# One-hots for sixteen tiles at a time: a ring of two large groups instead of three small ones in a graph kernel

## The chip, the cores and the metric

The kernel runs on one NeuronCore of a Trainium2 chip, as one program. The metric is the device time of one execution in microseconds. Three executions of the kernel before gave 4310.07, 4312.65 and 4320.18 us; the median is 4312.65 us. Engines are called PE (TensorE, matrix multiply), DVE (VectorE), ACT (ScalarE), POOL (GpSimd) and SP (SyncE, which issues most DMAs here).

## The reference, cut to what matters

The computation is four graph layers in a row over the same 206,250 edges (`src`, `dst`, `edge_weight`) and 6,250 nodes of 64 features, each followed by a residual add and a layer norm:

```python
edge_index = jnp.stack([src, dst])
x = _layernorm(x + _L0_gnn_ref(x, edge_index, ...))              # two graph convolutions
x = _layernorm(x + _L1_gnn_ref(x, edge_weight, src, dst, ...))   # two weighted means over neighbours
x = _layernorm(x + _L2_gnn_ref(x, src, dst, ...))                # degree-normalised sums
x = _layernorm(x + _L3_gnn_ref(x, edge_index, ...))              # a small network on each edge
```

Three of the four need sums of the form "for each destination node, add up rows of its sources": `jax.ops.segment_sum(x[src], dst, ...)`. The kernel turns those into dense matrix products. For this it first builds the matrix that counts (and one that weights) the edges between each source and each destination. The change is in that build alone.

## The kernel before, in words

**Tiles and windows.** Edges are sorted by destination. Two destinations (`W = 2`) make a window, and a window's edges lie in one tile of 128 slots, one slot per partition. There are `NWIN` = 3136 tiles, 64 for each of the 49 blocks of 128 destinations. 128 tiles, two blocks, are one chunk, the unit in which edges are fetched and prepared; there are 24.5 chunks.

**What the build does for a tile.** DVE makes a one-hot of each edge's source within its block (`hot_s`, 128 columns) and one of its source block and destination (`columns`, 98 columns, `CW`), and multiplies the latter by the three bf16 parts of the edge's weight (`products`, 3 x 98 columns). The 98 plain and 294 weighted columns together are `hot_c`. PE multiplies them: three matmuls for a tile (L889, L891, L892). Four tiles (`WG = 4`) are a PE group: they fill two PSUM banks, with two sets of banks in turn (`PSETS = 2`), and ACT copies each set out with two instructions (L784) into the block's lines `a_line` and `w_half`, which SP stores to HBM. A block is 16 PE groups.

**How DVE's work is cut.** `hots(o)` makes the one-hots of `OCT = 8` tiles with three instructions: L630 (`columns`, 8 x 98 elements a partition), L632 (`hot_s`, 8 x 128) and L635 (`products`, 8 x 294). There are 392 such calls. They write into a ring of `HOTS = 3` places; before it writes place `o % 3`, `hots(o)` waits at L628 until PE has built all groups of `hots(o - 3)`. PE waits at L882 for `hots_made`, which L635 raises.

**What else is on DVE's queue.** The loop at L687 puts other work behind certain calls, in program order: `find` (L568 to L571, once a chunk: where the edges of a later chunk begin), `shape` (L580 to L599, once a chunk, cuts fetched edges into numbers), `split` (L607 to L609, once a chunk), `first_table` (L648 to L652, fourteen in all, in the first chunk), and `take_sums` (L659, once a block; it reduces the sums of block b - 2 from PSUM bank 5 and raises `block_taken`; L667 and L668 follow in one of seven). `take_sums(b - 2)` stands where `at == 1`, that is behind the second call of `hots` of block b.

**What else is on PE's queue.** Behind group 1 of a block PE begins `conv_quad` for the block before: thirteen quads, one behind each of the groups 1 to 13, each with four matmuls against the node table (L863) into bank 5 and four that transpose (L870), which ACT copies out (L764). `conv_quad(b - 1, 0)` writes bank 5 anew, so it waits until DVE has taken the sums of block b - 2 (`block_taken`); in block 1 it waits instead for all fourteen tables (`x_ready`). PE does its queue in order: groups 2, 3 and so on of block b stand behind that wait. In three of seven blocks `count_sources` (49 small matmuls, L823) follows the conv_quad of group 2. `turn` (L812) transposes the next chunk's numbers ahead of group 12 of an even block. In the first 14 groups PE also turns and multiplies the node features (`turn_x`, `sum_x`, L839 and L849), in exchange with `first_table`.

After the build come the seven dense and gather stages; the diff leaves them alone but for the place of the small tile `buckets`, written by ACT and read by DVE at the build's end.

Of the kernel before, what the change touches and what calls it, by code (L numbers as in the profile page):

```python
# [6 lines left out]
F32, I32, BF16 = mybir.dt.float32, mybir.dt.int32, mybir.dt.bfloat16  # L7
# [5 lines left out]
P = 128  # L13
N_NODES, N_EDGES, D = 6250, 206250, 64
BLOCKS = -(-N_NODES // P)
# [29 lines left out]
NWIN = BLOCKS * WPB  # L45
WCH = -(-NWIN // P)
CW = BLOCKS * W
WG, OCT = 4, 8
GROUPS_W = NWIN // WG
OCTS, PER_OCT = NWIN // OCT, OCT // WG  # L50
CHUNK_OCTS, OCTS_B = P // OCT, WPB // OCT
PER_CHUNK, PER_BLOCK = P // WG, WPB // WG
HOTS, PSETS, FETCHES = 3, 2, 3
WRONGS = WCH * P * P - N_EDGES
X3 = 3 * D
LINE = BLOCKS * P
# [21 lines left out]
S_BLOCKS = [b for b in range(BLOCKS) if b % PER_BANK < SORTED]  # L78
# [77 lines left out]
def build(nc, x_in, src_in, dst_in, w_in, edges_in, firsts_in, mats_in, rows_in, qb_in, e2b_in, out):  # L156
    from contextlib import ExitStack
    ctx = ExitStack()
    with ctx:
        def tensors_of(scope):  # L160
            return lambda name, shape, dt=F32: scope.enter_context(nc.sbuf_tensor(name, shape, dt))
# [27 lines left out]
        sb = tensors_of(ctx)  # L189
# [29 lines left out]
        sb = tensors_of(shared)  # L219
        tab = sb("tab", [P, 2, BLOCKS * X3 // 2])  # L220
# [5 lines left out]
        with scope:  # L226
            sb = tensors_of(scope)
            firsts = sb("firsts", [P, COLS], I32)
            below = sb("below", [P, COLS])
            win_iota = sb("win_iota", [P, WCH])  # L230
            win_first = sb("win_first", [P, WCH])
            iota_s = sb("iota_s", [P, P], BF16)
            iota_c = sb("iota_c", [P, CW], BF16)
            before_first = sb("before_first", [P, WCH])
            row_of = sb("row_of", [P, WCH, 2], I32)
            fetch = sb("fetch", [P, FETCHES, 2, 3, P], I32)
            half_dst = sb("half_dst", [P, P], I32)
            mask = sb("mask", [P, P], I32)
            bits = sb("bits", [P, 4, P], I32)
            wrong = sb("wrong", [P, P])  # L240
            target = sb("target", [P, P])
            weight_of = sb("weight_of", [P, W, P])
            shape_w = sb("shape_w", [P, 2, 2, P])

            nums = sb("nums", [P, 2, 2, P, 2], BF16)
            weights = sb("weights", [P, 2, P, 3, 2], BF16)
            weight_w = sb("weight_w", [P, 2, P])
            left_w = sb("left_w", [P, P])
            hot_s = sb("hot_s", [P, HOTS, OCT, P], BF16)
            a_line = sb("a_line", [P, 2, LINE], BF16)  # L250
            w_half = sb("w_half", [P, 2, LINE // 2])
            at_runs = sb("at_runs", [P, 2, AT_RUNS[0][1] * QUAD * P], BF16)
            wrong_sum = sb("wrong_sum", [P, 4])
            by_source = sb("by_source", [P, 2, BLOCKS], BF16)
            buckets = sb("buckets", [P, len(S_BLOCKS), BLOCKS])

        hot_c = tab[:, 1, :].bitcast(BF16).rearrange("p (s o k c) -> p s o k c", s=HOTS, o=OCT, k=4)


        scope = ExitStack()  # L260
        with scope:
            sb = tensors_of(scope)
# [75 lines left out]
        with scope:  # L338
            sb = tensors_of(scope)
# [50 lines left out]
        def bank(k):  # L390
            return acc[:, k * BANK:(k + 1) * BANK]
# [170 lines left out]
        def vector_build(dve):  # L562
# [3 lines left out]
            def find(c):  # L566

                step(v.tensor_scalar(below[:, :], firsts[:, :], win_first[:, c:c + 1], None, ALU.is_lt, ALU.add,  # L568
                                     accum_out=before_first[:, c:c + 1]))
                v.tensor_scalar(row_of[:, c, 0:1], before_first[:, c:c + 1], -1.0, 0.0, ALU.add, ALU.max)  # L570
                v.tensor_scalar(row_of[:, c, 1:2], before_first[:, c:c + 1], 1.0, None, ALU.max)\  # L571
                    .then_inc(rows_found, 1)
# [29 lines left out]
            def split(c):  # L602

                parts, w = weights[:, c % 2, :, :, :], weight_w[:, c % 2, :]
                left = left_w[:, :].unsqueeze(2).to_broadcast([P, P, 2])
                dve.wait_ge(chunk_laid, c + 1)
                step(v.tensor_tensor(left_w[:, :], w, parts[:, :, 0, 0], ALU.subtract))  # L607
                step(v.tensor_copy(parts[:, :, 1, :], left))
                step(v.tensor_tensor(parts[:, :, 2, :], left, parts[:, :, 1, :], ALU.subtract))  # L609

            def spread(number, columns):

                return number.unsqueeze(2).to_broadcast([P, OCT, columns // 2, 2])

            def paired(t):
                return t.rearrange("p a (n two) -> p a n two", two=2)

            def ramp(iota, columns):
                return iota.rearrange("p (n two) -> p n two", two=2).unsqueeze(1)\
                    .to_broadcast([P, OCT, columns // 2, 2])  # L620

            def hots(o):

                c, at = o // CHUNK_OCTS, o % CHUNK_OCTS * OCT
                low2, column2 = (nums[:, c % 2, k, at:at + OCT, :] for k in range(2))
                parts = weights[:, c % 2, at:at + OCT, :, :]
                if o >= HOTS:
                    dve.wait_ge(group_built, (o - HOTS + 1) * PER_OCT)  # L628
                columns, products = hot_c[:, o % HOTS, :, 0, :], hot_c[:, o % HOTS, :, 1:, :]
                v.tensor_tensor(paired(columns), ramp(iota_c[:, :], CW), spread(column2, CW), ALU.is_equal)\  # L630
                    .then_inc(columns_made, 1)
                v.tensor_tensor(paired(hot_s[:, o % HOTS, :, :]), ramp(iota_s[:, :], P), spread(low2, P),  # L632
                                ALU.is_equal)
                dve.wait_ge(columns_made, o + 1)
                v.tensor_tensor(products.rearrange("p o k (n two) -> p o k n two", two=2),  # L635
                                paired(columns).unsqueeze(2).to_broadcast([P, OCT, 3, CW // 2, 2]),
                                parts.unsqueeze(3).to_broadcast([P, OCT, 3, CW // 2, 2]),
                                ALU.mult).then_inc(hots_made, 1)
# [48 lines left out]
            for o in range(OCTS):  # L687
                c, k = divmod(o, CHUNK_OCTS)
                hots(o)
                if k == 1 and c + 3 < WCH:  # L690
                    find(c + 3)
                if k == 3 and c + 1 < WCH:
                    shape(c + 1)
                if k == 13 and c + 1 < WCH:
                    split(c + 1)
                for x_c in (2 * (o - 3), 2 * (o - 3) + 1):
                    if 0 <= x_c < CHUNKS:
                        first_table(x_c)
                b, at = divmod(o, OCTS_B)
                if at == 1 and b >= 2:  # L700
                    take_sums(b - 2)
# [98 lines left out]
        def tensor_build(pe):  # L800
# [77 lines left out]
            for g in range(GROUPS_W):  # L878
                c, i = divmod(g, PER_CHUNK)
                if i == 12 and c + 1 < WCH:  # L880
                    turn(c + 1, sum(b < g // PER_BLOCK for b in S_BLOCKS))
                pe.wait_ge(hots_made, g // PER_OCT + 1)  # L882
                if g >= PSETS:
                    pe.wait_ge(group_laid, g - PSETS + 1)
                for k in range(WG):
                    to = bank(g % PSETS * 2 + k // 2)[:, (k % 2) * BANK // 2:(k % 2) * BANK // 2 + 2 * CW]
                    o, j = g // PER_OCT % HOTS, g % PER_OCT * WG + k
                    s, cols = hot_s[:, o, j, :], hot_c[:, o, j]
                    mm(to, s, cols[:, 0:2, :].rearrange("p a n -> p (a n)"), start=k % 2 == 0, stop=True,  # L889
                       skip_group_check=True)  # L890
                    mm(to[:, CW:], s, cols[:, 2, :], start=False, stop=True, skip_group_check=True)  # L891
                    last = mm(to[:, CW:], s, cols[:, 3, :], start=False, stop=True, skip_group_check=True)  # L892
                last.then_inc(group_built, 1)
                if g < CHUNKS:
                    turn_x(g)
                if 0 <= g - 2 < CHUNKS:
                    sum_x(g - 2)
                b, at = divmod(g, PER_BLOCK)
                if b >= 1 and 1 <= at <= QUADS:
                    conv_quad(b - 1, at - 1)  # L900
                if b - 1 in S_BLOCKS and at == COUNTED_AT:
                    count_sources(S_BLOCKS.index(b - 1), c + 1 + (i >= 12))
                if b - 1 in S_BLOCKS and at == BUCKETS_AT:
                    sum_buckets(S_BLOCKS.index(b - 1), c + 1 + (i >= 12))
# [1889 lines left out]
```

## Time and profile before

| | |
|---|---|
| three executions | 4310.07, 4312.65, 4320.18 us (median 4312.65) |
| the profiled execution | 4315.21 us, its span 4313.4 us, mean granted PE clock 0.921 of full |
| instructions | 90312 |
| busy over the whole span | PE 84%, PEld 63%, DVE 69%, ACT 39%, POOL 43% |

The page cuts the span into 40 slices of 108 us. The build fills the first eleven:

```profile
PE   7888888898887778888477786798889999999997
PEld 6888888888876653333222332598666666666665
DVE  8999999999877752444444444244667767777676
ACT  4888888888878840000000000000222222222222
PEclk9999999999989989998688887799999999999998
```

Each digit is the busy share of a slice in tenths; PEclk is the granted TensorE clock in tenths. PEld is the weight load, which overlaps PE. In the rows further down, a row of the timeline gives start (us from the span's beginning), duration in us, engine, line, operation, operands, how many instructions were merged, and in brackets the idle time of the engine before it and what ended that. A DVE instruction's duration overlaps the next one's start: the time from start to start is the rate, not the duration.

### The profile page before, as it was taken

The numbers are of one execution on the slowest core, as the hardware profiler recorded it, in microseconds if no ns is written. First come the engines' busy times: TensorE is split into PE (matmuls) and PEld (weight loads), VectorE is DVE, ScalarE is ACT, GpSimd is POOL, SyncE is SP. The second block draws the span as 40 slices with busy tenths as digits, with TensorE's granted clock in tenths as the row PEclk, the third lists the DMA queues.
The fourth block names the chain that finished last, engine by engine and source line by source line (L and its number), as shares of the span: only waits on it lengthen the run. The fifth ranks groups of instructions, "written<-read, shape, count | busy, mean of one in ns | idle before, by whom it ended". The sixth has DMA issues, their size and how long they took to land.

```text
span 4313.4 us, 90312 instructions
## 1 busy us (share of the span) xinstructions
PE 3622.9 (84%) x36043; PEld 2714.0 (63%) x36044; DVE 2969.4 (69%) x5334; ACT 1680.0 (39%) x5041; POOL 1864.6 (43%) x1803
## 2 busy tenths in 40 slices
PE   7888888898887778888477786798889999999997
PEld 6888888888876653333222332598666666666665
DVE  8999999999877752444444444244667767777676
ACT  4888888888878840000000000000222222222222
POOL 1000000000000001577777777700777777777775
PEclk9999999999989989998688887799999999999998
DMA  3777777777866679999699999796444444444444
GB/s 145 290 288 293 296 277 293 280 294 288 314 213 228 225 252 380 334 287 288 157 260 260 285 257 294 180 390 233 116 118 121 118 120 119 122 117 120 116 124 93
DMA packets 431793, 969.03 MB, mean 225 GB/s; under 512 B 80335, under 2 KB 356585, under 8 KB 406025
## 3 DMA queue, kind: packets, MB, share of 16 engines
q1 hardware_dynamic: 371497, 899.18, 61.7%
q0 software_dynamic: 59872, 64.00, 7.9%
q8 instruction: 291, 4.77, 0.4%
q14 instruction: 133, 1.09, 0.1%
HBM read 641.05 MB, written 321.95 MB: 223 GB/s over the span
## 4 chain that ended last, share of the span: by engine, by line
POOL 29%; DVE 27%; PE 22%; issue 11%; ACT 8%; DMA 3%; POOLq 0%; DVEq 0%; ACTq 0%; SPq 0%
POOL recs_d L1955 16%; POOL e_rows L1979 13%; DVE tab L635 10%; ACT stream L2011 6%; DVE hot_s L632 5%; PE acc L2613 4%; DVE tab L630 4%; PE acc L2674 3%; PE acc L2685 2%; PE acc L2642 2%; PE acc L2580 2%; PE acc L2649 1%; PE acc L991 1%; PE acc L2660 1%; DMA stream<-w_d 1%
## 5 line engine op out<-in xcount | busy, mean ns | idle before, releaser
L1979 POOL DMA_INDIRECT e_rows<-parts_d,e_gidx x980 | 963.1, 983 | 505.0 <-issue 294.1
L1955 POOL DMA_INDIRECT recs_d<-recs,places_i x735 | 798.6, 1087 | 223.9 <-issue 223.9
L2580 PE MATMUL acc<-stream,tab 128*64 128x512 f32 (+1 forms) x2548 | 666.6, 619 | 59.0 <-DMA stream<-w_d 57.5
L889 PE MATMUL acc<-tab,hot_s 128*128 128x196 bf16 x3136 | 619.8, 249 | 68.2 <-DVE tab L635 31.5
L891 PE MATMUL acc<-tab,hot_s 128*128 128x98 bf16 x3136 | 585.4, 210 | 5.4 <-issue 5.4
L892 PE MATMUL acc<-tab,hot_s 128*128 128x98 bf16 x3136 | 584.3, 210 | 2.3 <-issue 2.3
L635 DVE TENSOR_TENSOR tab<-tab,weights 128x2352 bf16<-128x2352 bf16 x392 | 540.3, 1378 | 0.0
L784 ACT CAST a_line<-acc 128x392 bf16<-128x392 f32 x784 | 472.1, 602 | 125.7 <-PE acc L892 109.8
L2580 PEld LDWEIGHTS acc<-stream,tab 128*64 128x64 f32 x2548 | 203.1, 148 | 445.6 <-issue 378.0
L557 POOL DMA_INDIRECT fetch<-edges_in,row_of x50 | 67.0, 1341 | 956.7 <-DVE row_of L571 948.8
L784 ACT COPY w_half<-acc 128x392 f32<-128x392 f32 x784 | 474.8, 606 | 0.0
L764 ACT CAST at_runs<-acc 128x512 bf16<-128x512 f32 (+1 forms) x637 | 434.2, 682 | 47.1 <-PE acc L870 46.9
L2049 ACT ACTIVATE e_h<-acc 128x512 f32<-128x512 f32 x287 | 171.2, 597 | 632.2 <-PE acc L2660 349.0
L2332 DVE SCALAR_TENSOR_TENSOR e_left<-acc,e_msg 128x448 f32<-128x448 f32 (+1 forms) x287 | 180.7, 630 | 316.2 <-ACT e_msg L2057 315.8
L2674 PE MATMUL acc<-e_pair,e_h 128*128 128x128 f32 x2296 | 390.7, 305 | 0.0
L2674 PEld LDWEIGHTS acc<-e_pair,e_h 128*128 128x128 f32 x2296 | 314.4, 199 | 95.3 <-issue 66.2
L889 PEld LDWEIGHTS acc<-tab,hot_s 128*128 128x128 bf16 x3136 | 310.5, 99 | 95.9 <-issue 55.4
L863 PE MATMUL acc<-tab,a_line 128*128 128x192 bf16 x2401 | 308.1, 249 | 53.7 <-DVE sums_d L659 44.3
L1967 POOL DMA_INDIRECT d_fetch<-edges_in,d_row_of x28 | 34.9, 1247 | 731.8 <-DVE d_row_of L2224 595.1
L892 PEld LDWEIGHTS acc<-tab,hot_s 128*128 128x128 bf16 x3136 | 312.6, 100 | 6.6 <-issue 5.4
L891 PEld LDWEIGHTS acc<-tab,hot_s 128*128 128x128 bf16 x3136 | 305.3, 97 | 5.7 <-issue 5.4
L2011 ACT ACTIVATE stream<-stream 128x128 bf16<-128x128 bf16 x980 | 286.1, 296 | 0.0
(284 smaller groups left out, 6797.5 us busy)
## 6 DMA issues: line engine op xcount, KB each, us to landing
stream<-w_d SPq DMA_DIRECT2D x168, 1792.0 KB, 21.1
w_d<-w_half SPq DMA_DIRECT2D x98, 1568.0 KB, 9.4
a_d<-a_line SPq DMA_DIRECT2D x49, 1568.0 KB, 5.8
stream<-a_d SPq DMA_DIRECT2D x49, 1568.0 KB, 6.8
stream<-at_d SPq DMA_DIRECT2D x84, 896.0 KB, 16.5
e_lowT<-recs_d SPq DMA_DIRECT2D x126, 448.0 KB
at_d<-at_runs SPq DMA_DIRECT2D x49, 896.0 KB, 4.1
at_d<-at_runs SPq DMA_DIRECT2D x49, 640.0 KB
```

What stands on the lines that cost most here:

```text
L635: v.tensor_tensor(products.rearrange("p o k (n two) -> p o k n two", two=2), paired(columns).unsqueeze(2).to_broadcast([P, OCT, 3, CW // 2 ...
L764: nc.scalar.copy(at_runs[:, run, (t - first) * QUAD * P:(t - first) * QUAD * P + cols], bank(6 + m % 2)[:, 0:cols]).then_inc(at_laid, 1)
L784: ins = nc.scalar.copy(to, of[:, :, m])
L863: last = mm(bank(5)[:, 0:X3], line[:, s * P:(s + 1) * P], x3(0)[:, s, :], start=s == 0, stop=s == BLOCKS - 1)
L889: mm(to, s, cols[:, 0:2, :].rearrange("p a n -> p (a n)"), start=k % 2 == 0, stop=True, skip_group_check=True)
L891: mm(to[:, CW:], s, cols[:, 2, :], start=False, stop=True, skip_group_check=True)
L892: last = mm(to[:, CW:], s, cols[:, 3, :], start=False, stop=True, skip_group_check=True)
L1955: pool.indirect_dma_start(recs_d, bass.IndirectOffsetOnAxis(places_i[:, i % 2, t:t + 1], 0), recs[:, i * TPB + t, :], None, bounds_check=S ...
L1979: pool.indirect_dma_start(e_rows[:, i % GRING, t, :], None, parts_d, bass.IndirectOffsetOnAxis(e_gidx[:, i * EG + t:i * EG + t + 1], 0)).t ...
L2011: ins = nc.scalar.activation(junk[:, n % 2, at:at + P], counts_of(n % STREAMS)[:, s * P:(s + 1) * P], ACT.Copy, accum_out=deg_b[:, n % 2, ...
L2580: last = mm(to[s % 2 * D:(s % 2 + 1) * D], table[:, s, :], wide_pieces[:, i % WIDE_SLOTS, 0:cols, :, d * P // 2:(d + 1) * P // 2], start=s ...
L2674: last = mm(to[:, 2 * k * D:2 * k * D + width], e_h[0:width, n % 2, k * P:(k + 1) * P], e2_pair[0:width, 0:width], start=False, stop=True, ...
```

## The change

`OCT` becomes 16 and `HOTS` becomes 2. So `hots` is called 196 times, each call makes the one-hots of 16 tiles with the same three instructions at twice their size, and the ring holds 2 x 16 = 32 tiles where it held 3 x 8 = 24. Since 2 x 16 tiles of `hot_c` no longer fit into the half of `tab` that held the ring, the odd place gets a tile of its own, and `buckets` moves into what is left of `tab`. The calls after which `shape` and `split` stand are renumbered (behind 48 and 112 tiles of the chunk, where it was 32 and 112; `find` now follows 32 tiles instead of 16). `first_table` is called in fours instead of twos. `take_sums` stays behind call number 1 of its block, which now stands for 32 tiles instead of 16.

```diff
-WG, OCT = 4, 8
+WG, OCT = 4, 16
...
-HOTS, PSETS, FETCHES = 3, 2, 3
+HOTS, PSETS, FETCHES = 2, 2, 3
...
-            buckets = sb("buckets", [P, len(S_BLOCKS), BLOCKS])
-
-        hot_c = tab[:, 1, :].bitcast(BF16).rearrange("p (s o k c) -> p s o k c", s=HOTS, o=OCT, k=4)
+            hot_c_odd = sb("hot_c_odd", [P, OCT, 4, CW], BF16)
+
+        even = OCT * 4 * CW // 2
+        hot_c = [tab[:, 1, 0:even].bitcast(BF16).rearrange("p (o k c) -> p o k c", o=OCT, k=4), hot_c_odd]
+        buckets = tab[:, 1, even:even + len(S_BLOCKS) * BLOCKS].rearrange("p (i b) -> p i b", i=len(S_BLOCKS))
...
-                columns, products = hot_c[:, o % HOTS, :, 0, :], hot_c[:, o % HOTS, :, 1:, :]
+                columns, products = hot_c[o % HOTS][:, :, 0, :], hot_c[o % HOTS][:, :, 1:, :]
...
-                if k == 3 and c + 1 < WCH:
+                if k == 2 and c + 1 < WCH:
                     shape(c + 1)
-                if k == 13 and c + 1 < WCH:
+                if k == 6 and c + 1 < WCH:
                     split(c + 1)
-                for x_c in (2 * (o - 3), 2 * (o - 3) + 1):
+                for x_c in range(4 * (o - 2), 4 * (o - 1)):
                     if 0 <= x_c < CHUNKS:
                         first_table(x_c)
...
-                    s, cols = hot_s[:, o, j, :], hot_c[:, o, j]
+                    s, cols = hot_s[:, o, j, :], hot_c[o][:, j]
```

## Rows read from the trace of the kernel before

**Rows 1.** Windows view, the build on all engines: length, busy time and instructions, clock, DMA.
```profile
20.60:1167.30 1146.70, 1014.11 (x15460) 972.01 (x15461) 1126.15 (x1897) 973.03 (x2310) 61.22 (x44) 0.97 0.72 278
```

**Rows 2.** Groups by line and form, the three instructions of `hots`: busy us, mean ns.
```profile
L635 DVE TENSOR_TENSOR tab<-tab,weights 128x2352 bf16<-128x2352 bf16 x392 | 540.3, 1378 | 0.0
L632 DVE TENSOR_TENSOR hot_s<-iota_s,nums 128x1024 bf16<-128x1024 bf16 x392 | 269.0, 686 | 0.0
L630 DVE TENSOR_TENSOR tab<-iota_c,nums 128x784 bf16<-128x784 bf16 x392 | 221.0, 564 | 11.0 <-PE acc L892 9.0
```

**Rows 3.** Timeline of DVE, first third of an even block.
```profile
372.69 1.89 DVE L568 TENSOR_SCALAR_CACHE_REDUCE below<-firsts,win_first 128x1612 f32<-128x1612 int32 x1
...
374.76 0.35 DVE L659 TENSOR_REDUCE sums_d<-acc 128x64 f32<-128x192 f32 x1
375.02 0.56 DVE L630 TENSOR_TENSOR tab<-iota_c,nums 128x784 bf16<-128x784 bf16 x1
375.50 0.69 DVE L632 TENSOR_TENSOR hot_s<-iota_s,nums 128x1024 bf16<-128x1024 bf16 x1
376.10 1.38 DVE L635 TENSOR_TENSOR tab<-tab,weights 128x2352 bf16<-128x2352 bf16 x1
377.39 0.56 DVE L630 TENSOR_TENSOR tab<-iota_c,nums 128x784 bf16<-128x784 bf16 x1
...
379.76 0.22 DVE L580 TENSOR_SCALAR half_dst<-fetch 128x128 int32<-128x128 int32 x1
...
383.30 0.56 DVE L630 TENSOR_TENSOR tab<-iota_c,nums 128x784 bf16<-128x784 bf16 x1
```

**Rows 4.** Timeline of DVE, `split` in the odd block that follows.
```profile
408.50 0.33 DVE L607 TENSOR_TENSOR left_w<-weight_w,weights 128x128 f32<-128x128 f32 x1
...
409.65 0.57 DVE L630 TENSOR_TENSOR tab<-iota_c,nums 128x784 bf16<-128x784 bf16 x1
```

**Rows 5.** Waits of DVE and of PE in the build: us in total, times, longest.
```profile
DVE tab L630 <- PE acc L892: 9.0, 9, 2.1
...
PE acc L863 <- DVE sums_d L659: 44.3, 37, 2.7
```

**Rows 6.** Timeline of PE at full clock: a quad, a group, the next quad.
```profile
620.06 0.49 PE L863 MATMUL acc<-tab,a_line 128*128 128x192 bf16 x4
...
620.61 0.25 PE L889 MATMUL acc<-tab,hot_s 128*128 128x196 bf16 x1
...
621.32 0.49 PE L863 MATMUL acc<-tab,a_line 128*128 128x192 bf16 x4
```

**Rows 7.** Timeline of PE behind two waits for `take_sums`, the second at 557 us.
```profile
375.25 0.80 PE L863 MATMUL acc<-tab,a_line 128*128 128x192 bf16 x4 [2.73 <-DVE sums_d L659]
...
377.58 0.84 PE L863 MATMUL acc<-tab,a_line 128*128 128x192 bf16 x4
...
557.45 0.49 PE L863 MATMUL acc<-tab,a_line 128*128 128x192 bf16 x4 [2.70 <-DVE sums_d L659]
```

**Rows 8.** Windows view of PE alone: length, busy, granted clock, DMA share, GB/s.
```profile
333.40:374.20 40.80, 36.49 (x560) 1.00 0.74 282
374.40:381.00 6.60, 5.75 (x48) 0.50 1.07 397
558.60:565.30 6.70, 6.70 (x97) 0.50 0.90 315
...
1022.90:1026.10 3.20, 3.20 (x31) 0.50 1.06 439
```

**Rows 9.** Timeline: last matmul of a group, then the DVE instruction that waited for it.
```profile
82.53 0.21 PE L892 MATMUL acc<-tab,hot_s 128*128 128x98 bf16 x1
82.77 0.57 DVE L630 TENSOR_TENSOR tab<-iota_c,nums 128x784 bf16<-128x784 bf16 x1 [0.90 <-PE acc L892]
```

**Rows 10.** Timeline of PE: `count_sources`, and a wait for `first_table` in the first chunk.
```profile
605.79 1.37 PE L823 MATMUL acc<-ones_bf,a_line 128*128 128x1 bf16 x49
37.86 1.13 PE L849 MATMUL acc<-mats,xT 64*128 64x128 f32 x8 [2.67 <-DVEq L654]
```

## The prediction, made before the changed kernel ran

> **What bounds the kernel now.** I read the windows view over the build first. From the first to the last `hots` 1146.7 us pass, and DVE is busy for 1126.2 of them, 98% [rows 1]. PE is busy 1014 and ACT 973 us: both have slack on average, but only 12 to 15%. The rest of the kernel is not touched, so the change is worth what it does to these 1146.7 us. The groups by line say what DVE does there: the three instructions of `hots` hold 1030 us of its busy time [rows 2]. The waits come next: DVE waited for PE to free a place of the ring 9 times, 9.0 us in all [rows 5]. So a ring of three places of 8 tiles hides nearly everything that PE does irregularly. PE waited 37 times for `take_sums`, up to 2.7 us [rows 5]. In the kernel before this costs nothing, because DVE has work ahead of it. It is the wait that I follow below.
>
> **Part 1: half as many, twice as large instructions.** The timeline gives starts: L630 at 375.02, L632 at 375.50, L635 at 376.10, the next L630 at 377.39 [rows 3]. So one call takes 0.48 + 0.60 + 1.29 = 2.37 us. Between 1024 and 2352 elements the time grows by 0.69 us, 0.52 ns an element. This leaves 0.48 - 0.41 = 0.07 us fixed for L630, and the same 0.07 for the other two. 196 calls fall away, with 3 x 0.07 us each: 196 x 0.21 = 41 us, taken as 40. A call for 16 tiles then takes 2 x 2.37 - 0.21 = 4.53 us. The bounds: 0, if large instructions don't run at that slope, and 92 us, if the whole fixed part of the durations went. The durations have a fixed part of 686 - 1024 x 0.52 = 153 ns [rows 2]; start to start has 70, since the next instruction begins some 0.08 us before the end of the one before (375.02 + 0.56 against 375.50) [rows 3]. I take 40, as starts are what adds up.
>
> The Trainium skill (VectorE: DVE Perf Modes, the section on the TRN2 errata) says that operations on SBUF data pay a fixed extra latency for each instruction, measured as about 150 cycles, so that a large tile pays once what small ones pay each time. The duration in rows 2 agrees with its figure, the starts in rows 3 show that half of it is already overlapped. By the rule's full figure the saving would be 92 us.
>
> **Part 2: the ring.** Before, `hots(o)` waited for `hots(o - 3)`; now it waits for `hots(o - 2)`, all four of its PE groups. What matters is the order of three things in a block. PE, behind group 1, stands before the first conv_quad until DVE has done `take_sums`. That stands on DVE's queue behind the second `hots` of the block. The third `hots` waits until groups 0 to 3 are built, and groups 2 and 3 are queued on PE behind that first quad. So in each block DVE finishes the second `hots` and `take_sums`, and only then may PE begin what the third `hots` needs. Before, groups 2 and 3 belonged to the second call, and were needed only three calls later.
>
> I walk through an even block, from the moment at which its first `hots` is done. DVE: the second `hots` 4.53, `find` 2.07 (372.69 to 374.76), `take_sums` 0.26 (374.76 to 375.02) [rows 3]: free at 6.86. PE: groups 0 and 1 take 0.71 each (620.61 to 621.32) [rows 6] and it then waits from about 1.5. It starts the quad 0.23 us after DVE is through (375.25 against 375.02) [rows 3, 7], at 7.09, having waited 5.6 us. A quad and a group take 1.26 us at full clock (620.06 to 621.32) [rows 6]. Group 3 is built after two such pairs and the 0.2 us of the last matmul: 2.72, at 9.81; DVE starts 0.03 us behind (82.74 to 82.77) [rows 9], at 9.84. **DVE stands 2.98 us.** In an odd block there is no `find`: PE waits 3.5 instead of 5.6 us, and DVE stands the same 2.98.
>
> What is late next: at full clock PE needs 4 x 1.26 = 5.04 us for the four groups of a middle call, against 4.53 on DVE. In an even block `shape` (379.76 to 383.30, 3.54 us) [rows 3] covers the 0.5 us; in an odd one `split` (408.50 to 409.65, 1.15 us) [rows 4] does, and the last call of a block has two groups without a quad. I allow 2 us in the whole build, between 0 and 12 (0.5 us in each odd block). `shape` and `split` stay ahead of what reads them (group 12's `turn`; the next chunk), so moving them costs nothing; ACT's `lay` and the stores of `w_half` have the time in which PE waits.
>
> The stall is in blocks 2 to 48, and in block 1, where the same quad waits for the last two tables, now behind the second `hots` too: 48 x 2.98 = 143 us. In 21 blocks `count_sources` stands between groups 2 and 3: 21 x 1.37 = 29 us [rows 10]. The 9 us of DVE's waits before [rows 5] are of the kind that now falls into these; I subtract them. The first chunk: tables come in fours, and `sum_x` on PE has to go to and fro with them; PE waited 2.67 us for one such pair before [rows 10]. I take 5 us, between 0 and 12. The tail after the last `hots` has four groups in place of two: 1 us, as two of 0.71 with little beside them.
>
> **Part 3: PE's clock.** The rows show what waits of this length do. Behind one of 2.73 us PE worked at the lower level, 1.2 GHz: the clock granted from 374.4 to 381.0 is 0.50 [rows 7, 8], and a quad and a group took 2.33 us (375.25 to 377.58) [rows 7] instead of 1.26. Behind one of 2.70 us the quad still ran at 2.4 GHz (0.49 for the four), and the lower level came 1.1 us later, for 6.7 us [rows 7, 8]. From 330 to 1026 us there are ten such stretches, of 3.2 to 6.7 us, the shortest full-speed time between two of them 40.8 us (333.4 to 374.2) [rows 8]. At the low level the stall is 0.23 + 2 x 2.33 + 0.28 + 0.03 = 5.2 us: 2.2 more. The waits now are 3.5 and 5.6 us in every block, and a chunk of two blocks will last some 50 us. I take one such stretch a chunk, as the full-speed times of 40.8 us and more suggest, and 1.6 us for each, between the 2.2 of a stretch that covers the whole stall and about 1 of a short one that begins within it: 25 x 1.6 = 40 us. Bounds: 0, and 48 x 2.2 = 106 us.
>
> **The sum.** -40 (instructions) + 143 (stall) + 29 (counts) + 40 (clock) + 5 + 1 (ends) + 2 (odd blocks) - 9 (waits of before) = +171 us. On the profiled execution's own 4315.21 us this gives 4486; the median of the runs is 2.6 us lower, which gives 4484 us.
>
> **The rivals.**
> A. The forecast, 4484 us: a stall in each block, the low clock about once a chunk.
> B. The same stall with the clock hardly falling, 171 - 40 = +131: 4444 us. For it: most of the 37 waits before left the stall's work at full clock. Against it: the waits grow from 2.7 to 3.5 and 5.6 us.
> C. The low clock covers every stall: +171 - 40 + 106 = +237, 4550 us. For it: two waits of 3.5 us and more. Against it: full-speed times of 40.8 us and more between stretches [rows 8]. The Trainium skill (TensorE: Matmul & The Clock Gate, the section on HAM oscillation) describes bursts of matmuls with waits between them in which each burst starts cold; rows 7 bear this out for one wait of two.
> D. The other side: faster. The stall doesn't bind, because groups 2 and 3 are built while DVE still has work. That needs a stall below (40 - 5 - 1) / 48 = 0.7 us a block instead of 2.98, thus work of over 2.2 us on DVE between `take_sums` and the third `hots`. With no stall at all it is -40 + 6 = -34, 4279 us. I see none in the queue: `shape` stands behind the third call, not ahead of it.
> E. The large instructions save nothing, +40: 4524 us. Nothing in the starts speaks for it.
> F. The fixed part of the durations goes in full, 92 instead of 40: 4432 us. The overlapping starts speak against it.
>
> **How the numbers follow.** A 0.60, B 0.16, C 0.10, D 0.05, E 0.05, F 0.04. The predicted time is A's, 4484 us. A's own bounds, with the ends of its small terms, are 4455 to 4515. The range reaches to B and F and to C, leaving out D and the outer part of B and C: 4430 to 4555 us. Measurements of this kernel can tell about 0.2%, 9 us, from no change. Faster by more than that is D, less the part of it in which some stall eats the gain: 0.04; within: 0.01; slower: 0.95.
>
> **What would show it right or wrong.** In the profile after: L635 with 196 instructions of about 2.6 us, starts 4.53 us apart where DVE is free; DVE waiting for PE's L892 about 48 times, near 3 us each at full clock and up to 5.2 (4.4 to 6.6 with a count), in all some 220 us at L630; PE waiting for L659 about 47 times, 3.5 and 5.6 us in turn; DVE's busy share in the build down from 98% to near 83%; more stretches of low PEclk, about one each 50 us; the build ending near 1340 instead of 1167 us, and nothing changed behind it. Wrong would be a chain in which L630 seldom waits (D), or a mean length of the stalls well off 3 us, which would mean that PE's queue is not what I read.

## The result: slower by 4.9%, and the profile after

The changed kernel takes 4526.42 us in the median (4516.94 to 4545.18, four runs) against 4314.21 us before. The ratio is 1.0492, with a 95% interval from 1.046 to 1.0524. The forecast was slower, 4484 us, range 4430 to 4555. The sign, the mechanism and the range held; the size was 42 us short.

The page of the changed kernel, engine totals and the forty slices (of 113 us each, the build fills twelve):

```profile
span 4514.7 us, 89724 instructions
...
PE 3659.3 (81%) x36043; PEld 2760.0 (61%) x36044; DVE 2934.0 (65%) x4746; ACT 1687.7 (37%) x5041; POOL 1844.2 (41%) x1803
...
DVE  7888788788887776244434444434567677677776
...
PEclk8999899899898998999869888889899999999999
```

DVE has 35 us less of busy time than before and yet the span is 201 us longer. The windows view shows that all of it is in the build (length; busy and count of PE, PEld, DVE, ACT, POOL; clock; DMA share; GB/s), which answers to [rows 1]:

```profile
20.50:1373.50 1353.00, 1070.39 (x15434) 1026.12 (x15435) 1090.67 (x1309) 978.83 (x2307) 41.57 (x44) 0.91 0.60 235
```

1146.7 us became 1353.0, +206; what lies behind the build became 5 us shorter. DVE is busy for 81% of the build instead of 98%. The waits of the build, DVE's and PE's, answer to [rows 5]:

```profile
DVE tab L632 <- PE acc L894: 237.5, 58, 6.5
DVE hot_c_odd L632 <- PE acc L894: 9.3, 19, 1.9
DVE tab L650 <- PE acc L851: 4.8, 4, 2.1
DVE sums_d L661 <- PE acc L865: 3.0, 1, 3.0
...
PE acc L865 <- DVE sums_d L661: 194.7, 47, 5.2
```

DVE's 9 us of waiting at the first instruction of `hots` (L632 now) became 246.8 us. PE waited in all 47 blocks from 2 on for `take_sums` (L661), 5.2 and 3.3 us in turn (3.1 in the last three even ones). Here is one even block on DVE, which answers to [rows 3]:

```profile
384.92 2.60 DVE L637 TENSOR_TENSOR hot_c_odd<-hot_c_odd,weights 128x4704 bf16<-128x4704 bf16 x1
387.44 1.88 DVE L570 TENSOR_SCALAR_CACHE_REDUCE below<-firsts,win_first 128x1612 f32<-128x1612 int32 x1
...
389.50 0.35 DVE L661 TENSOR_REDUCE sums_d<-acc 128x64 f32<-128x192 f32 x1
394.63 0.98 DVE L632 TENSOR_TENSOR tab<-iota_c,nums 128x1568 bf16<-128x1568 bf16 x1 [4.79 <-PE acc L894]
395.52 1.22 DVE L634 TENSOR_TENSOR hot_s<-iota_s,nums 128x2048 bf16<-128x2048 bf16 x1
396.66 2.60 DVE L637 TENSOR_TENSOR tab<-tab,weights 128x4704 bf16<-128x4704 bf16 x1
```

The second call ends, `find` and `take_sums` follow at once, and then DVE stands 4.79 us before the third call. Here is the same stretch on PE, and then the clock around it (length, busy, granted clock, DMA share, GB/s):

```profile
389.99 0.80 PE L865 MATMUL acc<-tab,a_line 128*128 128x192 bf16 x4 [5.19 <-DVE sums_d L661]
...
392.32 0.84 PE L865 MATMUL acc<-tab,a_line 128*128 128x192 bf16 x4
...
394.39 0.21 PE L894 MATMUL acc<-tab,hot_s 128*128 128x98 bf16 x1
...
394.43 0.49 PE L865 MATMUL acc<-tab,a_line 128*128 128x192 bf16 x4
```
```profile
387.40:394.00 6.60, 4.01 (x34) 0.50 0.94 373
394.30:417.90 23.60, 18.09 (x279) 1.00 0.55 214
418.10:421.30 3.20, 3.20 (x29) 0.50 0.89 376
```

The low stretch begins at 387.3 us, while PE idles. PE had idled 5.19 us, began at 1.2 GHz, needed 2.33 us for a quad and a group as in [rows 7], and built the last tile of group 3 at 394.60. DVE starts 0.03 us later. Behind the shorter wait of an odd block at 2.4 GHz the stall is 2.85 us:

```profile
255.96 0.49 PE L865 MATMUL acc<-tab,a_line 128*128 128x192 bf16 x4 [3.32 <-DVE sums_d L661]
```
```profile
258.66 0.98 DVE L632 TENSOR_TENSOR tab<-iota_c,nums 128x1568 bf16<-128x1568 bf16 x1 [2.85 <-PE acc L894]
```

### The profile page after: what moved, and what is told of

The parts are those of the page before. It is cut to its first block, busy times and chain, and to the rows that moved or that the text cites. A ratio compares the mean times of both kernels' runs of the same rounds, so it can differ in the third digit from the quotient of the medians.

```text
span 4514.7 us, 89724 instructions
## 1 busy us (share of the span) xinstructions
PE 3659.3 (81%) x36043; PEld 2760.0 (61%) x36044; DVE 2934.0 (65%) x4746; ACT 1687.7 (37%) x5041; POOL 1844.2 (41%) x1803
## 4 chain that ended last, share of the span: by engine, by line
POOL 29%; PE 24%; DVE 23%; issue 11%; ACT 11%; DMA 2%; POOLq 0%; DVEq 0%; ACTq 0%; SPq 0%
POOL recs_d L1957 15%; POOL e_rows L1981 13%; ACT stream L2013 6%; DVE hot_c_odd L637 5%; PE acc L2615 4%; DVE tab L637 4%; DVE hot_s L634 4%; PE acc L2676 3%; DVE hot_c_odd L632 2%; PE acc L2582 2%; ACT at_runs L766 2%; PE acc L2644 2%; PE acc L2687 2%; PE acc L891 2%; PE acc L865 2%
## 5 line engine op out<-in xcount | busy, mean ns | idle before, releaser
L2582 PE MATMUL acc<-stream,tab 128*64 128x512 f32 (+1 forms) x2548 | 652.8, 609 | 19.4 <-DMA stream<-w_d 17.6
L559 POOL DMA_INDIRECT fetch<-edges_in,row_of x50 | 47.4, 949 | 1153.7 <-DVE row_of L573 1145.8
L865 PE MATMUL acc<-tab,a_line 128*128 128x192 bf16 x2401 | 331.3, 262 | 201.9 <-DVE sums_d L661 194.7
L891 PE MATMUL acc<-tab,hot_s 128*128 128x196 bf16 x1568 | 337.8, 265 | 22.1 <-DVE tab L637 16.9
L891 PE MATMUL acc<-hot_c_odd,hot_s 128*128 128x196 bf16 x1568 | 307.6, 248 | 49.0 <-DVE hot_c_odd L637 30.8
L865 PEld LDWEIGHTS acc<-tab,a_line 128*128 128x128 bf16 x2401 | 202.5, 104 | 210.1 <-issue 206.8
L893 PE MATMUL acc<-tab,hot_s 128*128 128x98 bf16 x1568 | 313.5, 220 | 0.0
L894 PE MATMUL acc<-tab,hot_s 128*128 128x98 bf16 x1568 | 311.6, 219 | 0.0
L893 PE MATMUL acc<-hot_c_odd,hot_s 128*128 128x98 bf16 x1568 | 290.9, 209 | 0.5 <-issue 0.4
L894 PE MATMUL acc<-hot_c_odd,hot_s 128*128 128x98 bf16 x1568 | 290.2, 209 | 0.0
L2013 ACT ACTIVATE stream<-stream 128x128 bf16<-128x128 bf16 x980 | 286.1, 297 | 0.0
```

The source lines that it names most:

```text
L865: last = mm(bank(5)[:, 0:X3], line[:, s * P:(s + 1) * P], x3(0)[:, s, :], start=s == 0, stop=s == BLOCKS - 1)
L2013: ins = nc.scalar.activation(junk[:, n % 2, at:at + P], counts_of(n % STREAMS)[:, s * P:(s + 1) * P], ACT.Copy, accum_out=deg_b[:, n % 2, ...
L2582: last = mm(to[s % 2 * D:(s % 2 + 1) * D], table[:, s, :], wide_pieces[:, i % WIDE_SLOTS, 0:cols, :, d * P // 2:(d + 1) * P // 2], start=s ...
```

## The experiments

The theory: the stall is made by an order. The third call needs groups 2 and 3, these stand on PE behind the first quad, this waits for `take_sums`, and that stands on DVE behind the second call, which is twice as long now. The low clock behind PE's wait makes the stall longer. Rivals: the ring, two places of sixteen tiles, is too shallow for PE's rate; or the low clock has no part in it. Each experiment's ratio is to runs of the kernel before on the same chip. On those chips that kernel took some 1% longer (medians 4358.45 and 4356.63 us), so ratios and the length of the build are compared, not times across chips. `after_again` is the changed kernel once more, on the chip of the later runs.

| run | ratio, 95% interval | build, us | DVE's waits at the first instruction of `hots`, us |
|---|---|---|---|
| before | 1 | 1146.7 | 9 |
| changed kernel | 1.0492 (1.046 to 1.0524) | 1353.0 | 247 |
| after_again | 1.0482 (1.045 to 1.0515) | 1358.9 | 251 |
| take_early | 1.0002 (0.9975 to 1.0028) | 1147.2 | 40 |
| tables_early | 0.9975 (0.9951 to 1.0000) | 1125.7 | 20 |
| quads_later | 1.0149 (1.012 to 1.0177) | 1212.8 | 104 |
| before_take_late | 1.0635 (1.0579 to 1.0692) | 1433.7 | 278 |
| small_ring_two | 1.027 (1.0209 to 1.0331) | 1271.6 | 119 |
| keep_busy | 1.0331 (1.0263 to 1.04) | 1280.7 | 172 |
| half_busy | 1.0357 (1.0319 to 1.0394) | 1299.0 | 191 |

The build is counted from the first start of `hots` to the end of its last instruction, in the profiled execution.

**take_early: the order undone on DVE.**

```diff
                 b, at = divmod(o, OCTS_B)
-                if at == 1 and b >= 2:
+                if at == 0 and b >= 2:
                     take_sums(b - 2)
```

> The changed kernel with one edit: take_sums stands behind the first call of hots of its block instead of the second. Theory (the stall comes from the order take_sums, first quad, groups 2 and 3, third call): PE no longer waits behind group 1, DVE's waits at the first instruction of hots fall from 247 us to under 60, low-clock stretches of PE become rarer (under 15), and the time is the one before less most of the 40 us of the fewer instructions: 4280 to 4320 us. Rival (a ring of two places of 16 is too shallow in itself, since PE needs 5.04 us for four groups with quads and DVE 4.53 for a call): the waits move to the other calls, and the time stays above 4400 us.

The ratio is 1.0002, so one digit takes back the whole 4.9%. PE's wait for `take_sums` is gone, and the waits of the build are:

```profile
DVE tab L632 <- PE acc L894: 24.3, 25, 6.5
DVE hot_c_odd L632 <- PE acc L894: 16.1, 26, 1.9
...
PE acc L891 <- DVE hot_c_odd L637: 41.2, 21, 2.2
```

PE now waits for DVE's one-hots again, as in the kernel before. The ring of two large places is thus deep enough, if nothing in the queues crosses it: the rival falls. There are 12 stretches of low clock from 55 us to the end of the build, where the changed kernel had 45. The saving of 40 us does not show: DVE waits 31 us more than before at `hots`, and 7 us at the first tables.

**tables_early: the rest of it.** In take_early 16 of the 40 us of waits at `hots` stood in the first two blocks, where the tables come in fours (the expectation has 20 of 41).

```diff
-                for x_c in range(4 * (o - 2), 4 * (o - 1)):
+                for x_c in range(4 * o - 6, 4 * o - 2):
...
-                if at == 1 and b >= 2:
+                if at == 0 and b >= 2:
```

> The changed kernel with take_sums behind the first call of its block, and the fourteen first tables one call earlier (two behind the second call, then four behind each of the next three). In the kernel with take_sums alone moved, 20 of the 41 us of waits stood in blocks 0 and 1. Theory: these fall to under 8 us, the build is 10 to 20 us shorter than before, ratio to the kernel before 0.995 to 0.998. Rival (the tables' exchange with PE costs the same wherever it stands): ratio 1.000.

The waits at `hots` fell to 20 us, under 1 us of it in the first two blocks, and the build is 21 us shorter than before, just over what was expected; but the time is only 11 us better, with an interval that reaches 1.0000. This kernel is the fastest of all here, if it is faster at all. What is known of the other 10 us stands in the last section.

**quads_later: the order undone on PE.** The quads move behind groups 3 to 15, so groups 2 and 3 no longer stand behind the one that waits. `take_sums` stays where the change has it.

```diff
-                if b >= 1 and 1 <= at <= QUADS:
-                    conv_quad(b - 1, at - 1)
+                if b >= 1 and 3 <= at <= QUADS + 2:
+                    conv_quad(b - 1, at - 3)
...
-                if b >= 1 and 1 <= i <= QUADS:
-                    lay_turned(b - 1, i - 1)
+                if b >= 1 and 3 <= i <= QUADS + 2:
+                    lay_turned(b - 1, i - 3)
```

> The changed kernel with the thirteen quads of a block behind groups 3 to 15 instead of 1 to 13, on PE and on ACT; take_sums stays behind the second call. Theory (groups 2 and 3 stand behind the first quad, which waits for take_sums): groups 0 to 3 are now built before that wait, so the 47 stalls of 3 to 6 us at the third call vanish, although PE still waits some 2 and 4 us in each block; DVE waits at most 100 us in all, mostly a few tenths at the fourth call, and the ratio to the kernel before is 1.00 to 1.02. Rival (DVE's stall is PE's rate behind a ring of large calls, whatever the order): ratio above 1.035.

The ratio is 1.0149. The stalls at the third call shrank from 231 us in 48 blocks to 55 us in 35. From the other side too, what matters is what is queued behind the wait. The 104 us of waits that are left are slightly over the 100 I had allowed. I also expected PE to wait some 2 and 4 us for `take_sums` in each block still; it waited 9 times, 12.0 us in all. PE now does a quad behind each of the last thirteen groups of a block, and a new wait shows: PE for ACT's copies, 122.6 us in 136 times instead of 17.9 us in 54.

```profile
PE acc L891 <- ACT w_half L786: 122.6, 136, 3.0
...
DVE tab L632 <- PE acc L894: 76.7, 57, 3.9
DVE hot_c_odd L632 <- PE acc L894: 27.2, 57, 2.1
```

**before_take_late: the same order with small calls and three places.**

```diff
-                if at == 1 and b >= 2:
+                if at == 3 and b >= 2:
```

(in the kernel before, calls of 8 tiles: `take_sums` behind 32 tiles, as the change has it)

> The kernel before (calls of 8 tiles, ring of three) with one edit: take_sums stands behind the fourth call of its block, thus behind 32 tiles as in the changed kernel. Theory (position against PE's queue is the cause): the fifth call waits for groups 2 and 3, which are queued behind the first quad; about 48 stalls of 3 to 5 us come although calls are small and the ring has three places, DVE waits 150 to 280 us in all, and the time is 4490 to 4560 us. Rival (the large calls or the ring of two are needed for the stall): it stays within 20 us of 4314.

The stall comes, without any large instruction and with the ring of three. An even block on DVE:

```profile
404.69 0.35 DVE L659 TENSOR_REDUCE sums_d<-acc 128x64 f32<-128x192 f32 x1
409.94 0.57 DVE L630 TENSOR_TENSOR tab<-iota_c,nums 128x784 bf16<-128x784 bf16 x1 [4.91 <-PE acc L892]
```

There are 48 such stalls at the fifth call, 5.0 us in the mean, 240 us, and 278 us of waits in all, within what was expected. The ratio would be 4588 us for a kernel of 4314, more than the 4490 to 4560 expected: the build grew by 287 us. `find` and `shape` both lie ahead of `take_sums` here, so PE waits 305.8 us for it, up to 9.7 us at once:

```profile
PE acc L863 <- DVE sums_d L659: 305.8, 47, 9.7
```

**small_ring_two: depth alone.**

```diff
-HOTS, PSETS, FETCHES = 3, 2, 3
+HOTS, PSETS, FETCHES = 2, 2, 3
...
-        hot_c = tab[:, 1, :].bitcast(BF16).rearrange("p (s o k c) -> p s o k c", s=HOTS, o=OCT, k=4)
+        hot_c = tab[:, 1, 0:HOTS * OCT * 4 * CW // 2].bitcast(BF16).rearrange("p (s o k c) -> p s o k c", s=HOTS, o=OCT, k=4)
```

> The kernel before with the ring's places cut from three to two, calls of 8 tiles kept: a ring half as deep as the changed one's. Theory (order, not depth): behind take_sums DVE still has the third call, 2.37 us, before the fourth needs groups 2 and 3, so a stall is 0.6 us at full clock and up to 2.8 at the low one, plus 1.4 with count_sources, and some tenths at other calls: 4350 to 4420 us. Rival (the number of places in the ring sets the stall): 4500 us or more, as in the changed kernel.

The ratio of 1.027 would be 4430 us for a kernel of 4314, a little above the 4350 to 4420 expected and well below the changed kernel, though this ring holds 16 tiles and the changed one 32. The stalls are where the theory puts them, 49 at the fourth call, but 1.43 us in the mean; another 49 us stand at other calls. Depth has a price, and it isn't the one paid by the change.

**keep_busy and half_busy: the clock's part.** PE does matmuls that nobody reads while it waits; they write a bank that the next quad writes anew.

```diff
                     if b >= 1:
+                        if m >= 2:
+                            pe.wait_ge(at_laid, m - 1)
+                        for _ in range(80 if b % 2 else 48):
+                            mm(bank(6 + m % 2)[:, 0:P], line[:, 0:P], ident_b[:, :], start=True, stop=True)
                         pe.wait_ge(block_taken, b)
```

(half_busy has 40 and 24)

> The changed kernel with matmuls that nobody reads, 80 or 48 of 128x128 a block, on PE ahead of its wait for take_sums, some 4.4 and 2.6 us of work in waits of 5.2 and 3.3 us. Theory (65 us of the stalls are the low clock that follows the waits): nearly no low-clock stretch is left, each stall falls to 2.85 us, 4.2 with count_sources, and the time falls by 50 to 65 us, to 4460 to 4480 us. Rival (the low clock does not matter, or falls nevertheless): 4515 us or more.

> As keep_busy, with 40 or 24 unread matmuls a block instead of 80 or 48: some 2.2 and 1.3 us of work in waits of 5.2 and 3.3 us, so that 3.0 and 2.0 us of idleness are left. The kernel before had idle stretches of 2.2 to 2.9 us at this place, with the low clock behind some. Theory (what counts is how long PE idles): about half of the stalls lose their low-clock part, 20 to 45 us less than the changed kernel. Rival (only a PE busy throughout the wait keeps the clock): less than 10 us less.

> The changed kernel itself once more, on the chip of this call, for the comparison with half_busy. Both theories: ratio 1.046 to 1.052 as before.

With keep_busy the clock is full from 105 us to the end of the build. One row shows it, and two the waits of DVE that are left:

```profile
105.00:1300.00 1195.00, 1099.49 (x17911) 1.00 0.67 262
```
```profile
DVE tab L632 <- PE acc L898: 166.4, 52, 6.4
...
DVE hot_c_odd L632 <- PE acc L898: 5.9, 12, 1.9
```

The 13 stalls of odd blocks without `count_sources` are then 2.78 us each, and DVE's waits are 75 us less. The build is 72 us shorter, though PE does more. The ratio falls from 1.0492 to 1.0331, which is 69 us on 4314; the interval of the second allows 40 to 99. Of its four runs three took 4516 to 4517 us and one 4475.57, so the ratio of the medians is 1.0363, and by it the gain is 56 us. The median, 4516.53 us, would as it stands fit the rival's "4515 us or more"; but that bound was set for a kernel before of 4314 us, and here that one took 4358.45. The stalls and the build decide it: some 70 of the 206 us are the clock, and the rival falls. half_busy takes off 60 us of build and 1.25% of time against after_again, 54 us: more than the 20 to 45 expected. PE's waits for `take_sums` are 105.0 us in 46 there, 2.9 us at most, and 16 stretches of low clock remain between 120 us and the end of the build, in place of 43 in the changed kernel. Half of the filler does most of the work.

## Why the prediction was right, and where it was off

**The instructions: right.** A call takes 4.54 us where nothing holds it: in the block above the chain of work, which gives the time of each until the next one starts, has

```profile
402.80 0.89 DVE hot_c_odd L632
403.69 1.13 DVE hot_s L634
404.82 2.52 DVE hot_c_odd L637
407.34 0.89 DVE tab L632
```

0.89 + 1.13 + 2.52 = 4.54, forecast 4.53. So 196 x (2 x 2.37 - 4.54) = 39 us is the 40 of the forecast, not the 92 of rival F (which by the 153 ns of [rows 2] is 588 x 0.153 = 90). Rival E falls as well.

**The order: right.** The stall at full clock was forecast at 2.98 and measured at 2.85 us, in the four blocks that the low clock left alone (7, 21, 35 and 46, the first of them shown above). The waits of PE were forecast at 5.6 and 3.5 us and are 5.2 and 3.3; I had let PE finish group 1 too early, 1.5 us behind the first call instead of 1.9 (384.81 against 382.89 in the block above). 48 x 2.85 = 137 us instead of 143.

**`count_sources`: too high.** keep_busy shows this term by itself, as its clock is full. Block 4 has no count, blocks 2 and 8 have one:

```profile
180.93 0.98 DVE L632 TENSOR_TENSOR tab<-iota_c,nums 128x1568 bf16<-128x1568 bf16 x1 [2.78 <-PE acc L898]
```
```profile
130.09 0.98 DVE L632 TENSOR_TENSOR tab<-iota_c,nums 128x1568 bf16<-128x1568 bf16 x1 [4.00 <-PE acc L898]
```
```profile
276.67 0.35 DVE L661 TENSOR_REDUCE sums_d<-acc 128x64 f32<-128x192 f32 x1
277.05 0.63 DVE L669 TENSOR_TENSOR r<-sums_d,r 128x448 f32<-128x448 f32 x1
277.71 0.47 DVE L670 TENSOR_SCALAR r<-r 128x448 f32<-128x448 f32 x1
281.09 0.98 DVE L632 TENSOR_TENSOR tab<-iota_c,nums 128x1568 bf16<-128x1568 bf16 x1 [2.91 <-PE acc L898]
```

The 49 matmuls of `count_sources` add 1.2 us, not 1.37, and in one of three such blocks the count is nearly free: there `take_sums` is followed by L669 and L670 (L667 and L668 before), which DVE does while PE counts. Over the 20 blocks from 2 on it is 1.0 us in the mean, some 20 us in all where I had 29. I had read past work on DVE that stands in the very gap.

**The clock: right in kind, wrong in number.** This is the term that was mis-sized. The 48 stalls sum to 231 us. Less 137 and 20, 74 us are left for the low clock, where I had 40; in keep_busy the same 48 stalls sum to 160 us, 71 less. The price of one was right: 44 stalls had part of a low stretch in them, 74 / 44 = 1.7 us each against 1.6. The number was not: 44 instead of 25. The step that failed was the inference from [rows 8] that two such stretches stay 40.8 us apart. The kernel before had waits of at most 2.7 us in this place, and in it this held. Behind waits of 3.3 and 5.2 us the full-speed time between two is 23.6 us in the rows above and 17.1 us at the least (479.4 to 496.5), and there is a stretch in nearly each block. The trace of the kernel before held the better reading: from 80 us to the end of its build PE idled for 2.1 us or more only 19 times, and each of the ten low stretches stands beside one of these. So it was the long waits that were rare, and a change that puts one into each block makes the stretches frequent. Rival C, all stalls in full at the low clock, had 106 us for it; the truth lies halfway between A and C.

**The small terms.** The first chunk was put at 5 us: the calls of blocks 0 and 1 other than the stall wait 7.1 us and the tables 4.8 us. The other calls were put at 2 us and wait 8.9 us, most of it in blocks with `count_sources` and just behind them: some 0.3 us in the first two calls of the next block, and up to 0.9 us in the fourth call. The sum by the trace is -40 + 231 + 8.9 + 7.1 + 4.8 - 9.0 = +203; the build grew by 206. The other 3 us are `take_sums`: with nothing overlapping its end, its 47 calls take 16.3 us instead of 13.0 from their start to the next one's, waits left out. The tail lies behind this sum: the first `take_sums` behind the last call waits 3.0 us instead of 1.3, where I had 1 us.

**The rivals.** D, no stall: take_early and tables_early show that D would have been the truth with `take_sums` one call earlier, and that it would have been worth between 0 and 0.25% and not 0.8%: more waits than before, at `hots` and at the tables, take 38 of the 40 us in take_early and 17 in tables_early. B, the clock hardly falling, had nothing for the 74 us.

## What to carry to other kernels

When the unit of a pipeline grows, ask for each step that was placed by a count of units what it is queued behind now, on its own engine, and who waits for that on the next; a ring with more tiles in it can have less slack if its last place needs work that is queued behind such a wait. Move those steps by the data they need, not by their number. A saving of some 70 ns on an instruction is lost to one wait of a few microseconds a block. If the wait is on TensorE, look at its clock too: here it added half as much again (74 us on 157).

## What the runs showed of the hardware

**The clock and PE's idle time.** How often a stretch at 1.2 GHz began during an idle time of PE, or within 1.4 us behind it, went with its length. In the kernel before (from 80 us on) it was 3 of 10 times for 2.1 to 2.4 us, 6 of 8 for 2.4 to 2.9, and the one time of 3.5 us. In half_busy (from 120 us on) it was 1 of 23 for 1.9 us and 15 of 21 for 2.9. In the changed kernel 44 of 48 stalls, behind waits of 3.1 us and more, had part of one in them, and in keep_busy, where PE idles 1.5 us at most from 105 us on, none began from there on. A kernel that does 3072 matmuls more on PE was faster by 1.2% (medians) to 1.5% (the ratios above) than the same without them.

**Long stretches at 1.2 GHz behind the build.** In the profiles of keep_busy, half_busy and tables_early the clock stays at the low level for 65 to 68 us soon after the build, although PE is busy. Here keep_busy, then tables_early (length, busy, granted clock, DMA share, GB/s):

```profile
1321.00:1388.00 67.00, 53.85 (x230) 0.50 0.39 108
```
```profile
1163.00:1230.00 67.00, 52.77 (x223) 0.50 0.44 128
```

PE is busy for 79 to 80% of it, mostly with f32 matmuls. From the end of the build to the first L2011 of the next stage (L2013 or L2017 in the changed files) it takes 74 to 76 us in these three, and 52 to 58 us in the other seven. That is some 20 us, as much as tables_early gains in the build, and may be why its time shows only half of the gain. It isn't shown: each kernel has one profile, and what lies behind the build varies between those of the experiments from 3161 us (after_again) to 3214 us (keep_busy), with 3212 us in tables_early and 3200 us in take_early, which has no such stretch there. What starts such a stretch is open too: the three have fewer low stretches in the build than the changed kernel, but the kernel before and take_early have as few and did not show it.
